# The residual's input rows: loaded a second time by DMA instead of turned by TensorE

## The chip, the cores and the metric

The kernel runs on one core of a Trainium2 chip. The metric is the device time of one execution in microseconds (us). The engines are TensorE (PE; PEld is its weight load), VectorE (DVE), ScalarE (ACT), GpSimd (POOL) and SyncE (SP); each runs its own list of instructions and waits on semaphores. SP only issues DMAs; POOL issues the indirect ones (gathers and scatters). All DMAs run on 16 DMA engines.

## The reference

N = 100000 nodes with D = 96 features, E = 25000 edges sorted by target, edge attributes of 32. The output is a graph layer with a residual sum and a layer norm:

```
def _egnn_conv(x, src, dst, edge_attr, W_msg, W_edge, W_root, b):
    msg = x[src] @ W_msg + edge_attr @ W_edge
    agg = jax.ops.segment_max(msg, dst, num_segments=x.shape[0])
    agg = jnp.where(jnp.isneginf(agg), 0.0, agg)
    return agg + x @ W_root + b
...
c1 = jax.nn.leaky_relu(_egnn_conv(X, src, dst, edge_attr, W1_msg, W1_edge, W1_root, b1))
c2 = jax.nn.leaky_relu(_egnn_conv(c1, src, dst, edge_attr, W2_msg, W2_edge, W2_root, b2))
...
x = _layernorm(x + _L0_gnn_ref(x, edge_index, edge_attr_32, ...), axis=-1)
```

## The kernel before

Most nodes have no incoming edge, so for them both layers are dense: c2 = leaky(leaky(x W1_root + b1) W2_root + b2), then x + c2 and the norm. The kernel computes this dense part for all rows, in 98 chunks of 1024 rows, and corrects the rows that edges reach afterwards. The edges are cut into 49 groups of 512. `x` lies in DRAM twice: `xrows`, in row order, and `xcols`, with the features as rows.

There are three stages, and every engine has its list for each, written by hand in slots (`slot_a`, `slot_b1`, `slot_b2`); semaphores tie them together. Tiles have two buffers, chosen by the parity of the slot.

- **Stage A**, 49 slots. A slot does one edge group and one dense chunk (0 to 48). POOL gathers the group's 512 target rows (XD) and 512 source rows (XG) out of `xrows`, four gathers of 128 rows each, after copying the indices. PE turns them, multiplies, DVE scans along the runs of equal targets, and the result goes as rows to `table1` in DRAM. Beside that PE looks up which source is itself a target (p_look), DVE and ACT count.
- **Stage B1**, 49 slots. A slot does one dense chunk (49 to 97) and gathers a group's aggregated source rows out of `table1` into XG, which SP stores to `agg_src`. Where a source is no target, the gather reads the table's one row of zeros.
- **Stage B2**, 49 slots: the second layer of the edge groups, the norm, and a scatter of the finished rows into the output.

A dense chunk: SP loads its columns into XT (`load_dense`, 96 x 1024). `h1_half` multiplies W1_root with a half (512 rows), ACT adds the bias into H1, DVE applies the leaky part (`leaky`, L855: it reads H1 twice), `c2_half` multiplies W2_root, ACT and DVE make C2. `x_half` turns the same half of XT back into rows, four transposes with the identity matrix into p_x in PSUM (in B1 into p_x and p_dst). DVE's `y_half` (L870) adds these to C2 and gives Y; `stats_half`, `mean_var_of`, `rstd_of` and `normalise` make the norm, and SP stores YN to the output.

In stage A PE's slot does the second `x_half` of a chunk early in the next slot, behind the look-up. In B1 the order on SP is: load the next chunk's columns, wait for the gather, store XG to `agg_src`, store a finished chunk.

Of the kernel before, what the change touches and what calls it, by code (L numbers as in the profile page):

```python
# [21 lines left out]
P = 128  # L22
# [47 lines left out]
def build(nc, xrows, xcols, ea_t, src_q, dst_q, dst_next_q, src_flat, dst_b, dst_prev_b, dst_shift_b,  # L70
          w1_msg, w1_edge, w1_root, b1, w2_msg, w2_edge, w2_root, b2, out):
    with ExitStack() as ctx:
# [66 lines left out]

        XT = sb("XT", [P, 2, CN])  # L140
        H1 = sb("H1", [P, 2, HN])
        C2 = sb("C2", [P, 2, HR, D])
# [32 lines left out]

        p_h1, p_c2, p_x = ps("p_h1"), ps("p_c2"), ps("p_x")
        p_src, p_dst, p_msg, p_row, p_look = ps("p_src"), ps("p_dst"), ps("p_msg"), ps("p_row"), ps("p_look")
# [7 lines left out]
        buckets_in = sem("buckets_in")  # L185
        xt_in = sem2("xt_in")
        ea_in = sem2("ea_in")
        run_in = sem2("run_in")
# [37 lines left out]
        h1_leaky = sem("h1_leaky")  # L226
        x_turned = sem("x_turned")
        c2_mm = sem("c2_mm")
# [60 lines left out]
        def _(sp):  # L289
# [21 lines left out]
            def load_dense(c):  # L311
                if c.past(1):
                    sp.wait_ge(x_turned, c.n * 2 - 2)
                sp.dma_start(XT[0:D, c.par, :], xcols[:, bass.ds(c.n * CN, CN)]).then_inc(xt_in[c.par], 16)

            def load_marks(s, g):
# [42 lines left out]

            load_dense(Step(0, 0))  # L360
            load_sources(Step(0, 0))

            def slot_a(s):
                g, c = s.shift(-1), s.shift(-3)
                if s.within(G):
                    load_marks(s, s)
                    load_attributes(s, s)
                if c.within(G):
                    store_dense(c, False)
                if g.within(G):  # L370
                    store_root(g)
                if s.within(G):
                    if s.past(0):
                        load_sources(s)
                    else:
                        load_dense(s.shift(1))
                if g.within(G):
                    store_rows(g)
                if s.within(G):
                    keep_targets(s)  # L380
                if g.within(G):
                    store_z1(g)
                if s.within(G) and s.past(0):
                    load_dense(s.shift(1))

            run_slots(sp, slot_a, 2, 3)

            def slot_b1(g):
                c = g.shift(G)
                if g.within(G - 1):  # L390
                    load_dense(c.shift(1))
                if g.within(G):
                    sp.wait_ge(xg_in[c.par], (c.turn + 1) * 16 * Q)
                    sp.dma_start(agg_src[bass.ds(g.n, 1), :, :].rearrange("g p f -> p (g f)"),
                                 XG[:, c.par, :, :].rearrange("p q f -> p (q f)")).then_inc(agg_out[c.par], 16)
# [105 lines left out]
        def _(pe):  # L501
# [17 lines left out]

            def x_half(c, h, to=(p_x, p_x)):  # L520
                pe.wait_ge(xt_in[c.par], (c.turn + 1) * 16)
                if to[0] is not to[1]:
                    pe.wait_ge(y_sum, c.n * 2 + h - 1)
                elif c.past(0) or h:
                    pe.wait_ge(y_sum, c.n * 2 + h)
                for r in range(HR):
                    last = pe.transpose(to[h][:, r * D:(r + 1) * D],  # L527
                                        XT[0:D, c.par, h * HN + r * P:h * HN + (r + 1) * P], ident[0:D, 0:D])
                last.then_inc(x_turned, 1)

            def c2_half(c, h):
# [24 lines left out]
            def slot_a(s):  # L556
# [7 lines left out]
                if g.within(G):  # L564
                    pe.wait_ge(geq_ready, g.n + 1)
                    pe.wait_ge(look_set, 1)
                    look_up(g, 0)
                    x_half(g, 1)
                if s.within(G):
# [14 lines left out]
                if s.within(G):  # L584
                    pe.wait_ge(xdt_ready, s.n + 1)
                    pe.matmul(p_dst[0:D, :], wr1[:], XDT[:, s.par, :], start=True, stop=True).then_inc(rootd_mm, 1)
                    x_half(s, 0)
                    pe.wait_ge(scanned, s.n + 1)
# [9 lines left out]

            h1_banks, c2_banks, x_banks = (p_h1, p_src), (p_c2, p_row), (p_x, p_dst)
            pe.wait_ge(root_act, G)  # L600
# [19 lines left out]
            def slot_b1(s):  # L620
                c = s.shift(G)
                for h in (0, 1):
                    h1_half(c, h, h1_banks)
                x_half(c, 0, x_banks)
                for h in (0, 1):
                    c2_half_b1(s, c, h)
                x_half(c, 1, x_banks)

# [180 lines left out]
        def _(dve):  # L809
# [54 lines left out]

            def y_half(c, h, bank=p_x):
                dve.wait_ge(c2_leaky, c.n * 2 + h + 1)
                dve.wait_ge(x_turned, c.n * 2 + h + 1)
                if h == 0 and c.past(1):
                    dve.wait_ge(y_ready, c.n - 1)
                dve.tensor_tensor(Y[:, c.par, h * HR:(h + 1) * HR, :], rows4(bank), C2[:, h, :, :], ALU.add)\  # L870
                   .then_inc(y_sum, 1)
# [98 lines left out]

            c2_banks, x_banks = (p_c2, p_row), (p_x, p_dst)
            dve.sem_inc(y_ready_v, G)

            def slot_b1(s):
# [10 lines left out]
                if s.within(G):  # L985
                    c2_half(c, 0, c2_banks[0])
                    c2_half(c, 1, c2_banks[1])
                    y_half(c, 0, x_banks[0])
                if s.shift(-1).within(G):
                    rstd_of(b)  # L990
                if s.within(G):
                    stats_half(c, 0)
                    y_half(c, 1, x_banks[1])

# [137 lines left out]
```

## Time before and its profile

| | |
|---|---|
| median of 3 runs | 1270.53 us (1270.45 to 1271.17) |
| the profiled execution | 1271.98 us, span 1270.1 us |
| mean granted TensorE clock | 0.905 of full speed |
| busy: PE, DVE, ACT, POOL | 989.0, 960.2, 797.2, 829.0 us |
| DMA | 230.52 MB, mean 181 GB/s |
| SP's DMA queue, POOL's DMA queue | 193.61 MB, 36.72 MB |

The span runs from the first to the last instruction. Busy time is the time in which an engine worked on an instruction, and doesn't say what it was worth: an engine may be busy on something nobody waits for. A wait is put down to what ended last before the waiting instruction began. "issue" is idle time for which the profile shows no other cause.

### The profile page before, as it was taken

The numbers are of one execution on the slowest core, as the hardware profiler recorded it, in microseconds if no ns is written. First come the engines' busy times: TensorE is split into PE (matmuls) and PEld (weight loads), VectorE is DVE, ScalarE is ACT, GpSimd is POOL, SyncE is SP. The second block draws the span as 40 slices with busy tenths as digits, with TensorE's granted clock in tenths as the row PEclk, the third lists the DMA queues.
The fourth block names the chain that finished last, engine by engine and source line by source line (L and its number), as shares of the span: only waits on it lengthen the run. The fifth ranks groups of instructions, "written<-read, shape, count | busy, mean of one in ns | idle before, by whom it ended". The sixth has DMA issues, their size and how long they took to land.

```text
span 1270.1 us, 28709 instructions
## 1 busy us (share of the span) xinstructions
PE 989.0 (78%) x5883; PEld 689.6 (54%) x5883; DVE 960.2 (76%) x3864; ACT 797.2 (63%) x2114; POOL 829.0 (65%) x939
## 2 busy tenths in 40 slices
PE   3888789788788888897688878787786777777772
PEld 2545555555455555554465656565554666665661
DVE  5868868778778788687576767677766888898893
ACT  2868768777678778687375656566554455554552
POOL 6777767777677767771655555565651577776775
PEclk9988878988888888798898889899997999999996
DMA  4767767877777777675677878787886555665660
GB/s 120 225 191 216 227 190 213 238 204 210 219 199 210 221 209 222 198 217 165 103 178 158 172 148 159 149 155 172 155 151 185 165 173 183 184 188 177 186 194 28
DMA packets 124775, 230.52 MB, mean 181 GB/s; under 512 B 26727, under 2 KB 53294, under 8 KB 124757
## 3 DMA queue, kind: packets, MB, share of 16 engines
q1 hardware_dynamic: 99668, 193.61, 47.9%
q0 software_dynamic: 25088, 36.72, 21.2%
q14 instruction: 14, 0.11, 0.0%
q8 instruction: 5, 0.08, 0.0%
HBM read 135.65 MB, written 86.80 MB: 175 GB/s over the span
## 4 chain that ended last, share of the span: by engine, by line
DMA 19%; issue 13%; DVE 8%; PE 5%; POOL 4%; DVEq 1%; ACT 1%; POOLq 1%; SPq 0%; ACTq 0%
DMA XG<-table,idx_s 11%; DMA agg_src<-XG 6%; POOL XG L440 4%; DVE SC L917 2%; DMA out_rows<-OUTR,idx_o 2%; PE p_row L649 2%; DVE STE L1049 1%; PE p_row L651 1%; PE p_row L650 1%; DVE YE L1041 1%; DVE CE L1036 1%; DVE MVE L1056 1%; ACT CE L802 1%; DMA XG<-agg_src 0%; POOL out_rows L491 0%
## 5 line engine op out<-in xcount | busy, mean ns | idle before, releaser
L440 POOL DMA_INDIRECT XG<-table,idx_s x196 | 198.3, 1012 | 149.0 <-DMA agg_src<-XG 80.0
L491 POOL DMA_INDIRECT out_rows<-OUTR,idx_o x196 | 199.6, 1018 | 99.8 <-issue 87.3
L708 ACT ACTIVATE YN<-Y,NM,RS 128x96 f32<-128x96 f32 x686 | 260.9, 460 | 6.0 <-DVE NM L897 3.5
L440 POOL DMA_INDIRECT XD<-in_xrows,idx_d x196 | 198.6, 1013 | 95.8 <-issue 50.4
L517 PE MATMUL p_h<-XT,wr 128*96 128x512 f32 x294 | 187.9, 726 | 77.7 <-DMA XT<-in_xcols 77.6
L440 POOL DMA_INDIRECT XG<-in_xrows,idx_s x196 | 200.0, 1020 | 59.7 <-issue 57.3
L855 DVE SCALAR_TENSOR_TENSOR H<-H 96x512 f32<-96x512 f32 x147 | 100.1, 681 | 101.8 <-ACT H L754 92.8
L870 DVE TENSOR_TENSOR Y<-p_x,C 128x384 f32<-128x384 f32 x147 | 80.7, 549 | 123.5 <-PE p_x L527 123.5
L553 PE MATMUL p_src<-ident,XG 128*96 128x128 f32 x392 | 69.6, 307 | 96.3 <-DMA XG<-in_xrows,idx_s 89.7
L879 DVE BATCH_NORM_STATS2 ST<-Y 128x6 f32<-128x96 f32 x784 | 143.1, 243 | 0.4 <-DVE Y L870 0.3
L649 PE MATMUL p_row<-wr,HDR 128*128 128x96 f32 x392 | 80.2, 287 | 58.4 <-DVE SC L917 58.4
L785 ACT ACTIVATE OUTR<-YE,NME,RSE 128x96 f32 (+1 forms) x196 | 75.5, 456 | 79.2 <-DVE NME L1031 79.2
L917 DVE TENSOR_TENSOR_SCAN SC<-RUN,SC,p_msg 96x512 f32<-96x512 f32 x96 | 121.7, 1268 | 1.5
L553 PEld LDWEIGHTS p_src<-ident,XG 128*96 128x96 f32 x392 | 48.5, 141 | 129.9 <-issue 122.5
L517 PEld LDWEIGHTS p_h<-XT,wr 128*96 128x96 f32 x294 | 49.7, 194 | 119.7 <-issue 109.7
L756 ACT ACTIVATE H<-p_h,b1s 96x512 f32<-96x512 f32 x49 | 33.5, 683 | 124.6 <-PE p_h L517 124.6
L527 PEld LDWEIGHTS p_x<-ident,XT 96*128 96x128 f32 x588 | 72.9, 159 | 63.7 <-issue 63.2
L536 PE MATMUL p_c<-wr,H 128*128 128x96 f32 x784 | 102.3, 273 | 0.0
L649 PEld LDWEIGHTS p_row<-wr,HDR 128*128 128x128 f32 x392 | 60.2, 194 | 71.0 <-DVE SC L917 36.7
L536 PEld LDWEIGHTS p_c<-wr,H 128*128 128x128 f32 x784 | 95.3, 192 | 0.0
L863 DVE TENSOR_TENSOR C<-p_c,C 128x384 f32<-128x384 f32 x147 | 79.9, 543 | 12.2 <-ACT C L687 11.4
L681 ACT ACTIVATE H<-p_h,b1c 96x512 f32<-96x512 f32 x98 | 67.0, 684 | 27.5 <-PE p_h L517 27.5
(129 smaller groups left out, 2427.6 us busy)
## 6 DMA issues: line engine op xcount, KB each, us to landing
XT<-in_xcols SPq DMA_DIRECT2D x98, 384.0 KB
out_rows<-YN SPq DMA_DIRECT2D x98, 384.0 KB
RUN<-same_run SPq DMA_DIRECT2D x98, 192.0 KB
SB<-in_src_flat SPq DMA_DIRECT2D x49, 256.0 KB
YE<-XD SPq DMA_DIRECT2D x49, 192.0 KB, 2.7
root_src<-RT SPq DMA_DIRECT2D x49, 192.0 KB
table<-ROW SPq DMA_DIRECT2D x49, 192.0 KB
z_dst<-HD SPq DMA_DIRECT2D x49, 192.0 KB, 2.8
```

The source lines that it names most:

```text
L440: pool.indirect_dma_start(out=to[:, par, q, :], out_offset=None, in_=rows, in_offset=bass.IndirectOffsetOnAxis(ap=idx[:, par, q:q + 1], ax ...
L491: pool.indirect_dma_start(out=out, out_offset=bass.IndirectOffsetOnAxis(ap=idx_o[:, g.par, q:q + 1], axis=0), in_=OUTR[:, g.par, q, :], in ...
L517: pe.matmul(to[h][0:D, :], wr1[:], XT[:, c.par, h * HN:(h + 1) * HN], start=True, stop=True)\
L536: last = pe.matmul(p_c2[:, r * D:(r + 1) * D], H1[:, h, r * P:(r + 1) * P], wr2[:], start=True, stop=True)
L553: last = pe.transpose(to[0:D, q * P:(q + 1) * P], src[:, par, q, :], ident[:])
L649: pe.matmul(to, HDR[:, r.par, q * P:(q + 1) * P], wr2[:], start=True, stop=False)
L708: last = act.activation(YN[:, c.par, r, :], Y[:, c.par, r, :], ACT.Identity, bias=NM[:, c.par, r:r + 1], scale=RS[:, c.par, r:r + 1])
L855: return dve.scalar_tensor_tensor(out=t, in0=t, scalar=SLOPE, in1=t, op0=ALU.mult, op1=ALU.max)
L863: dve.tensor_tensor(C2[:, h, :, :], rows4(bank), C2[:, h, :, :], ALU.max).then_inc(c2_leaky, 1)
L870: dve.tensor_tensor(Y[:, c.par, h * HR:(h + 1) * HR, :], rows4(bank), C2[:, h, :, :], ALU.add)\
L879: last = dve.bn_stats(ST[:, r, :], Y[:, c.par, r, :])
L917: dve.tensor_tensor_scan(SC[0:D, s.par, :], RUN[:, s.par, :], p_msg[0:D, :], start, ALU.min, ALU.max)\
```

## The change

`x_half` goes, with its PSUM bank p_x and its semaphore. In its place SP loads each chunk's 1024 rows out of `xrows` into a new SBUF tile XR (two buffers of 128 x 768, 3 KB in each partition per chunk), right behind each load of columns, in stages A and B1. `y_half` adds XR and C2, both in SBUF now. The load of columns waits for `c2_mm` in place of `x_turned`, and the load of rows waits for the sums of the chunk two before (`y_sum`).

```
+        XR = sb("XR", [P, 2, R, D])
...
-        p_h1, p_c2, p_x = ps("p_h1"), ps("p_c2"), ps("p_x")
+        p_h1, p_c2 = ps("p_h1"), ps("p_c2")
...
             def load_dense(c):
                 if c.past(1):
-                    sp.wait_ge(x_turned, c.n * 2 - 2)
+                    sp.wait_ge(c2_mm, c.n * 2 - 2)
                 sp.dma_start(XT[0:D, c.par, :], xcols[:, bass.ds(c.n * CN, CN)]).then_inc(xt_in[c.par], 16)
+
+            def load_rows(c):
+                if c.past(1):
+                    sp.wait_ge(y_sum, c.n * 2 - 2)
+                sp.dma_start(XR[:, c.par, :, :].rearrange("p r f -> p (r f)"),
+                             xrows[bass.ds(c.n * CN, CN), :].rearrange("(p r) f -> p (r f)", p=P)).then_inc(xr_in[c.par], 16)
...
                 if s.within(G) and s.past(0):
                     load_dense(s.shift(1))
+                    load_rows(s.shift(1))
...
-            def x_half(c, h, to=(p_x, p_x)):
-                pe.wait_ge(xt_in[c.par], (c.turn + 1) * 16)
...
-                last.then_inc(x_turned, 1)
...
-            def y_half(c, h, bank=p_x):
+            def y_half(c, h):
                 dve.wait_ge(c2_leaky, c.n * 2 + h + 1)
-                dve.wait_ge(x_turned, c.n * 2 + h + 1)
+                if h == 0:
+                    dve.wait_ge(xr_in[c.par], (c.turn + 1) * 16)
                 if h == 0 and c.past(1):
                     dve.wait_ge(y_ready, c.n - 1)
-                dve.tensor_tensor(Y[:, c.par, h * HR:(h + 1) * HR, :], rows4(bank), C2[:, h, :, :], ALU.add)\
+                dve.tensor_tensor(Y[:, c.par, h * HR:(h + 1) * HR, :], XR[:, c.par, h * HR:(h + 1) * HR, :],
+                                  C2[:, h, :, :], ALU.add)\
                    .then_inc(y_sum, 1)
```

PE's list in a slot of stage A, before, from the turn of the gathered sources (p_src) to the turn of the targets (p_dst):

```order
L553 MATMUL p_src<-ident,XG 96x128 x4
L516 REGISTER_ALU
L517 MATMUL p_h<-XT,wr 96x512
L542 ISA
L547 MATMUL p_look<-steps_hi,GEQ 128x197
L548 MATMUL p_look<-steps_lo,GEQ 128x197
L547 MATMUL p_look<-steps_hi,GEQ 128x197
L548 MATMUL p_look<-steps_lo,GEQ 128x197
L521 REGISTER_ALU
L525 REGISTER_ALU
L527 MATMUL p_x<-ident,XT 128x96 x4
L574 MATMUL p_msg<-XS,wm 96x512
```

and the same place with the change (line numbers of the changed kernel):

```order
L553 MATMUL p_src<-ident,XG 96x128 x4
L527 REGISTER_ALU
L528 MATMUL p_h<-XT,wr 96x512
L542 ISA
L547 MATMUL p_look<-steps_hi,GEQ 128x197
L548 MATMUL p_look<-steps_lo,GEQ 128x197
L547 MATMUL p_look<-steps_hi,GEQ 128x197
L548 MATMUL p_look<-steps_lo,GEQ 128x197
L569 REGISTER_ALU
L573 MATMUL p_msg<-XS,wm 96x512
```

The four transposes into p_x are gone from between the look-up and the message product; the second set, ahead of the turn into p_row, goes in the same way.

SP's list in a slot of stage B1 before, with the semaphores that each waits for (x_turned counts the transposes, xg_in the gathers, y_ready the norms):

```order
L314 ISA [waits x_turned]
L314 DMA XT<-in_xcols 96x1024
L393 ISA
L394 ISA [waits xg_in1]
L394 DMA agg_src<-XG 128x384
L328 REGISTER_ALU
L331 ISA [waits y_ready_v,y_ready]
L331 DMA out_rows<-YN 128x768
```

and with the change:

```order
L315 ISA [waits c2_mm]
L315 DMA XT<-in_xcols 96x1024
L320 ISA [waits y_sum]
L320 DMA XR<-in_xrows 128x768
L404 ISA
L405 ISA [waits xg_in1]
L405 DMA agg_src<-XG 128x384
L335 REGISTER_ALU
L338 ISA [waits y_ready_v,y_ready]
L338 DMA out_rows<-YN 128x768
```

One more load and one more wait (y_sum) stand between the load of columns and the store of gathered rows.

## Rows read from the trace of the kernel before

**Rows 1.** Windows, stages A and B1: us, busy by engine, clock, DMA share, GB/s

```profile
100.00:500.00 400.00, 339.92 (x1842) 216.22 (x1841) 308.30 (x1265) 301.54 (x854) 290.05 (x342) 0.87 0.74 212
612.00:960.00 348.00, 272.33 (x1659) 197.71 (x1660) 244.69 (x1153) 206.45 (x507) 202.15 (x237) 0.90 0.80 159
```

**Rows 2.** POOL's groups, 40 to 575 us: count, busy us, mean ns, idle and releasers

```profile
L440 POOL DMA_INDIRECT XD<-in_xrows,idx_d x184 | 186.3, 1012 | 90.2 <-issue 46.6 <-POOL idx_d L450 42.7 <-PE p_src L553 0.9
L440 POOL DMA_INDIRECT XG<-in_xrows,idx_s x182 | 185.4, 1019 | 55.5 <-issue 53.6 <-PE p_dst L553 1.8
L449 POOL COPY idx_s<-srci 128x4 int32 (+1 forms) x45 | 12.6, 279 | 0.1
L450 POOL COPY idx_d<-dsti 128x4 int32 (+1 forms) x45 | 9.4, 210 | 0.0
```

**Rows 3.** Timeline of POOL in stage A: start us, us, instruction

```profile
307.97 0.19 POOL L449 COPY idx_s<-srci 128x4 int32 x1
...
309.24 1.31 POOL L440 DMA_INDIRECT XD<-in_xrows,idx_d  x1 [0.96 <-POOL idx_d L450]
...
313.46 1.00 POOL L440 DMA_INDIRECT XD<-in_xrows,idx_d  x1 [0.30 <-issue]
...
319.67 0.20 POOL L449 COPY idx_s<-srci 128x4 int32 x1
```

**Rows 4.** Waits of DVE, 40 to 575 us: total us, times, longest

```profile
DVE Y L870 <- PE p_x L527: 118.3, 24, 6.2
```

**Rows 5.** Waits of PE, 40 to 575 us

```profile
PE p_src L553 <- DMA XG<-in_xrows,idx_s: 79.7, 24, 4.3
```

**Rows 6.** Waits of SP's queue, 612 to 960 us

```profile
SPq L394 <- DMA XG<-table,idx_s: 257.4, 48, 10.5
```

**Rows 7.** Chain of work in B1: start us, us, what

```profile
780.38 6.52 DMA XG<-table,idx_s
...
787.06 4.86 DMA agg_src<-XG
```

**Rows 8.** Groups of the whole span, the transposes into p_x

```profile
L527 PE MATMUL p_x<-ident,XT 96*128 96x96 f32 x588 | 82.8, 269 | 0.0
```

**Rows 9.** Timeline of the last group of stage A, PE

```profile
583.57 0.84 PE L527 MATMUL p_x<-ident,XT 96*128 96x96 f32 x4
...
589.59 0.49 PE L527 MATMUL p_x<-ident,XT 96*128 96x96 f32 x4
```

**Rows 10.** Timeline in stage B2, DVE's sum YE and POOL's scatters

```profile
1104.21 0.98 POOL L491 DMA_INDIRECT out_rows<-OUTR,idx_o  x1 [0.30 <-issue]
...
1106.68 0.55 DVE L1041 TENSOR_TENSOR YE<-YE,CE 128x384 f32 x1
1106.78 1.30 POOL L491 DMA_INDIRECT out_rows<-OUTR,idx_o  x1 [0.30 <-issue]
```

**Rows 11.** Timeline of DVE in stage A

```profile
308.98 0.68 DVE L855 SCALAR_TENSOR_TENSOR H<-H 96x512 f32<-96x512 f32 x1
...
313.36 0.56 DVE L870 TENSOR_TENSOR Y<-p_x,C 128x384 f32<-128x384 f32 x1
```

**Rows 12.** DMA queues, 612 to 960 us: packets, MB, share of 16 engines

```profile
q0 software_dynamic: 6024, 9.26, 42.2%
q1 hardware_dynamic: 18800, 46.02, 37.5%
```

**Rows 13.** DMA queue of POOL, 100 to 500 us

```profile
q0 software_dynamic: 8710, 13.41, 16.4%
```

**Rows 14.** Timeline of SP's queue in B1

```profile
779.74 0.35 SPq L314 DMA_DIRECT2D XT<-in_xcols  x1
...
788.37 0.35 SPq L314 DMA_DIRECT2D XT<-in_xcols  x1
...
792.68 0.33 SPq L394 DMA_DIRECT2D agg_src<-XG  x1
```

**Rows 15.** Waits of POOL, 612 to 960 us

```profile
POOL XG L440 <- DMA agg_src<-XG: 80.0, 27, 5.6
```

More of the change, by code:

```diff
@@ L186, in build @@
         xt_in = sem2("xt_in")
+        xr_in = sem2("xr_in")
         ea_in = sem2("ea_in")
@@ L226, in build @@
         h1_leaky = sem("h1_leaky")
-        x_turned = sem("x_turned")
         c2_mm = sem("c2_mm")
@@ L360, in _ @@
             load_dense(Step(0, 0))
+            load_rows(Step(0, 0))
             load_sources(Step(0, 0))
@@ L384, in slot_a @@
                     load_dense(s.shift(1))
+                    load_rows(s.shift(1))
             run_slots(sp, slot_a, 2, 3)
@@ L391, in slot_b1 @@
                     load_dense(c.shift(1))
+                    load_rows(c.shift(1))
                 if g.within(G):
@@ L518, in h1_half @@
                   .then_inc(h1_mm, 1)
-            def x_half(c, h, to=(p_x, p_x)):
-                pe.wait_ge(xt_in[c.par], (c.turn + 1) * 16)
[L522 to L528, printed above, removed]
-                last.then_inc(x_turned, 1)
             def c2_half(c, h):
@@ L567, in slot_a @@
                     look_up(g, 0)
-                    x_half(g, 1)
                 if s.within(G):
@@ L586, in slot_a @@
                     pe.matmul(p_dst[0:D, :], wr1[:], XDT[:, s.par, :], start=True, stop=True).then_inc(rootd_mm, 1)
-                    x_half(s, 0)
                     pe.wait_ge(scanned, s.n + 1)
@@ L596, in _ @@
             run_slots(pe, slot_a, 1, 1)
-            h1_banks, c2_banks, x_banks = (p_h1, p_src), (p_c2, p_row), (p_x, p_dst)
+            h1_banks, c2_banks = (p_h1, p_src), (p_c2, p_row)
             pe.wait_ge(root_act, G)
@@ L623, in slot_b1 @@
                     h1_half(c, h, h1_banks)
-                x_half(c, 0, x_banks)
                 for h in (0, 1):
                     c2_half_b1(s, c, h)
-                x_half(c, 1, x_banks)
             run_slots(pe, slot_b1, 1, 0)
@@ L969, in normalise_b1 @@
                 last.then_inc(y_ready_v, 1)
-            c2_banks, x_banks = (p_c2, p_row), (p_x, p_dst)
+            c2_banks = (p_c2, p_row)
             dve.sem_inc(y_ready_v, G)
@@ L987, in slot_b1 @@
                     c2_half(c, 1, c2_banks[1])
-                    y_half(c, 0, x_banks[0])
+                    y_half(c, 0)
                 if s.shift(-1).within(G):
@@ L992, in slot_b1 @@
                     stats_half(c, 0)
-                    y_half(c, 1, x_banks[1])
+                    y_half(c, 1)
             dve.wait_ge(sg_counted, 2 * G)
```

## The prediction

> **What bounds the kernel now.** I first cut the span into its stages by the busy times in windows [rows 1]. In stage A (up to about 580 us) no engine is full by its busy time, the DMA engines move 212 GB/s at a share of 0.74, and GpSimd (POOL) is busy 290 of 400 us. That share misleads, so the second view is POOL's groups of instructions in stage A [rows 2]: what it waited for outside itself (turns on TensorE) comes to 0.9 + 1.8 us in 535 us. All other gaps are its own: 0.30 us between two gathers and about 0.9 us behind its index copies. The timeline agrees: one copy of source indices starts at 307.97, the next at 319.67, so a group takes 11.70 us [rows 3], and 49 of these are 573 us. POOL's eight gathers and two copies are the clock of stage A. The reader is to see that the two largest waits there are followers: VectorE (DVE) sat 118.3 us before the residual sum, for a transpose [rows 4], but TensorE (PE) itself sat 79.7 us for gathered rows [rows 5], which is POOL again.
>
> Stage B1 (about 604 to 965 us) has another bound. SyncE's queue waited 257.4 us in it for the gather out of the table [rows 6]. The chain of work alternates between that gather, which lands 6.52 us behind its last issue, and the store of what it brought, 4.86 us [rows 7]; then POOL may fill that buffer again. So B1 is a loop over two buffers that runs through DMA. Stage B2 loads no dense columns and nothing in it is edited.
>
> **What goes away.** 784 transposes go, 588 of one form at 0.27 us by their matmuls [rows 8] and 196 of the other. In stage A they are work of an engine that waits for POOL; in B1 PE is not in the loop of gather, store and gather. DVE's 118.3 us [rows 4] will be found again ahead of its next operation that needs PE's output, the leaky of H, whose first half waits for the same gathered rows. I cost both at nothing, with POOL's 11.70 us per group as the cover. The one place where PE and DVE are waited for is the seam: POOL begins B1 only when the last group's counts are done. On PE's way there stand two sets of transposes, of 0.84 and 0.49 us [rows 9]. **Seam: -1.3 us.**
>
> **What comes in on POOL's side.** The sum Y read PSUM and SBUF; it now reads two SBUF tiles. Its own time stays: the same sum in stage B2 from two SBUF tiles takes 0.55 us [rows 10], the one from PSUM 0.56 [rows 11]. But the traces show what such an operand pair does to POOL. The scatter that began at 1106.78, 0.10 us into that two-SBUF sum, took 1.30 us where the one before, at 1104.21, took 0.98 [rows 10]. In stage A the gather at 309.24, begun inside the leaky of H (SBUF twice, 308.98 to 309.66), took 1.31; the gather at 313.46, begun inside today's Y out of PSUM, took 1.00 [rows 3, 11]. So today's Y doesn't hold POOL, and the changed one should. The Trainium skill's page "SBUF — State Buffer", section "Who interferes with whom", says that a VectorE instruction with two SBUF inputs contends with a GpSimd instruction that reads SBUF, and that the second to issue blocks fully. The rows agree on the contention; the full block would have been 0.45 us at 1106.78 where the row shows 0.32, and by the larger figure the term for stage A below would be 8 x 0.45 / 0.32 = 11 us.
>
> Price: 98 sums in stage A of 0.55 us, and POOL reads indices ten times in 11.70 us, so 98 x 0.55 x 10 / 11.70 = 46 sums meet a read, by half their length, 0.275 us: 12.7 us. The same reckoning can be tried on the leaky of H, which does this already: two per group at 0.68 us, over 45.7 groups in 535 us, gives 18 us. What POOL's groups show above the usual 1.00 us per gather and 0.19 per copy [rows 3] is 184 x 0.012 + 182 x 0.019 + 45 x 0.09 + 45 x 0.02 = 10.6 us [rows 2], 0.6 of it. I take 0.6 of 12.7: **stage A +8 us**, right on the path. Bounds: 0, if the sums fall into POOL's gaps; 98 x 0.55 = 54, if each blocks a whole length. In B1 POOL reads five times per 7.25 us (48 waits for a gather in 348 us [rows 6]), so the same sum gives 98 x 0.55 x 5 / 7.25 x 0.275 x 0.6 = 6.1 us, of which I take half, since every second set of gathers is off the chain: **B1 +3 us**.
>
> **What comes in on the DMA engines.** Each chunk gets a second load of 0.393 MB, 98 in all, 38.5 MB. SyncE's queue used 37.5% of B1's 348 us for 46.02 MB [rows 12], 2.84 us of all 16 engines per MB, so a load is 1.12 us. In stage A that raises the share from 0.74 by 1.12 / 11.70 to 0.84. Gathers will land somewhat later; PE, which sat 79.7 us for them, passes some of that on, and POOL needs PE's turns only two groups later, with 2.7 us of waits now. PE also loses the set of transposes ahead of its turns. I take 0, covered by that slack; without the cover it would be 49 x 1.12 = 55 us.
>
> In B1 the share is 0.80 and a slot 7.25 us, so the engines are idle 1.45 us of it, more than the 1.12. That is no proof that it fits. The gathers' queue takes 42.2% of B1 for 9.26 MB [rows 12], 15.9 us per MB, where in stage A it needs 16.4% of 400 us for 13.41 MB, 4.9 us per MB [rows 13]. So in B1 gather packets spend three times as long, and not on their bytes; some of that time may be shared with another load. Then the place of the new load: it is issued behind the column load, and the store that follows comes 7.3 us after that (779.74 to 787.06) or 4.3 us after it (788.37 to 792.68), in turn [rows 7, 14]. The store that the chain waits for is the first kind, when the new load should be through. The other kind meets it, but POOL waits for a store 27 times in 48 slots only [rows 15], so much of that delay is covered. Bounds: 0, and 48 x 1.12 = 54 us, if each load stretches its slot by its whole length. I take a quarter, since one load in two meets the chain's transfers and they overlap in part: **B1 +13 us**. SyncE now waits for the sums of the chunk before ahead of the new load; behind that wait stand the store of the gathered rows and the store of results. In B1 the sums are done at about the time of the issue and SyncE then waits 5.4 us a slot for the gather anyway, so that wait costs 0; it would cost what it exceeds those 5.4 us by. The column load's new condition, c2_mm, is met a slot's part earlier than the transposes were; nothing waits for it to be earlier, so it is worth 0.
>
> Sum: -1.3 + 8 + 3 + 13 = +22.7 us. The profiled execution took 1271.98 us around a span of 1270.1; the median of the runs is 1270.53, so I add to that: 1293 us. About 0.2% (2.5 us) is what a measurement of this kernel can tell from no change.
>
> **Rivals.**
> 1. The loads hide in B1. If an engine takes gather and load packets in turn, a gather packet waits for at most one load packet, and the new load only lengthens a queue that nobody on the chain waits for. For it: the 7.3 us gap. Against: the share of 0.80. Time: 1270.5 - 1.3 + 8 + 3 = 1280. The Trainium skill's page "DMA: Bandwidth & Descriptors", section "Queues, rings and completion order", says that engines go round the queues packet by packet, which is this mechanism; no row here shows the turns.
> 2. The DMA engines become B1's bound: each load adds its 1.12 us. For it: the share would come to 0.95. Time: 1270.5 - 1.3 + 8 + 3 + 54 = 1334.
> 3. No change: the sums fall beside POOL's reads and the loads hide, 1269 to 1273. Against it stand the 10.6 us that POOL already loses to two-SBUF operations.
> 4. Faster: at the seam the freed DVE and PE shorten the last group by more than the transposes. DVE's longest single wait for them is 6.2 us [rows 4]. If all of that came off the last group, the loads hid and POOL's reads cost nothing, the time would be 1264; it decides only if loads and reads together cost under 6 us. Against it: POOL, which sets when the last group's rows arrive, gets no earlier.
>
> **How the numbers follow.** Forecast (1284 to 1315) 0.50; rival 1 (1273 to 1284) 0.20; rival 2 (above 1315) 0.13; rival 3 0.10; rival 4 0.07. Slower by over 0.2% is 0.83, within it 0.10, faster 0.07. The range 1272 to 1332 leaves out rival 4, most of rival 3 and the upper half of rival 2, about 2 in 10.
>
> **What would show it.** In the changed profile stage A should last about 8 us longer, POOL's gathers there should average 1.03 us or more with several at 1.2 to 1.4, and those must begin inside Y. DVE's wait before Y should be gone and stand before H. The DMA share should come near 0.83 in A and 0.85 to 0.92 in B1, and B1 should grow by some 16 us, with stores that land later than now. B2 should keep its length. I am wrong if stage A is no longer paced by POOL, if B1 keeps its length or grows by over 40 us, or if Y waits for the new load.

## The result, and the profile after

The changed kernel takes 1325.32 us (median of 4 runs, 1321.2 to 1325.78) where the kernel before took 1270.78 us beside it: a ratio of 1.0415, 95% interval 1.0387 to 1.0443. It is slower, as forecast, but by 54.5 us where 22.7 were forecast.

Where the time went is read first from the gathers, whose first and last start mark the stages. The tile XG of the kernel before (count, shortest/median/longest ns, first and last start):

```profile
L440 POOL DMA_INDIRECT XG<-in_xrows,idx_s x196: 992/997/1477, 10.9 to 577.2; - x196
L440 POOL DMA_INDIRECT XG<-table,idx_s x196: 992/997/1522, 604.1 to 961.2; - x196
```

and of the changed kernel:

```profile
L451 POOL DMA_INDIRECT XG<-in_xrows,idx_s x196: 992/997/1542, 10.8 to 597.0; - x196
L451 POOL DMA_INDIRECT XG<-table,idx_s x196: 991/999/1477, 623.9 to 1015.4; - x196
```

Stage A ends 19.8 us later (577.2 to 597.0). From there to B1's first gather it is 26.9 us in both. B1 grows from 357.1 to 391.5, by 34.4 us. What follows (B2) is 1.0 us shorter. 19.8 + 34.4 - 1.0 = 53.2, which is the difference of the profiled spans, 1323.3 - 1270.1. So two stages hold all of it.

Windows of the changed kernel, stage A and the whole of B1, with the columns of [rows 1]:

```profile
100.00:500.00 400.00, 310.18 (x1532) 186.45 (x1530) 304.83 (x1239) 295.03 (x837) 294.76 (x330) 0.86 0.82 239
624.00:1015.00 391.00, 272.73 (x1328) 181.16 (x1327) 249.73 (x1181) 213.17 (x515) 216.22 (x243) 0.82 0.91 190
```

and of the kernel before, the whole of B1 (a little wider than in [rows 1]):

```profile
604.00:961.00 357.00, 279.27 (x1710) 202.94 (x1710) 251.28 (x1181) 210.30 (x514) 208.84 (x243) 0.90 0.78 156
```

In A the DMA share rose from 0.74 to 0.82, in B1 from 0.78 to 0.91. In A the engine that became busier is POOL (290.05 to 294.76 us) though it got through fewer instructions (342 to 330). Its groups between 40 and 575 us, which answer to [rows 2]:

```profile
L451 POOL DMA_INDIRECT XD<-in_xrows,idx_d x176 | 196.5, 1117 | 85.7 <-issue 43.0 <-POOL idx_d L461 40.9 <-PE p_src L553 1.8
L451 POOL DMA_INDIRECT XG<-in_xrows,idx_s x176 | 179.7, 1021 | 53.6 <-issue 53.0 <-PE p_dst L553 0.6
```

POOL still waits for nobody outside itself (1.8 and 0.6 us), so it still sets the pace. But one of its target gathers now takes 1117 ns where it took 1012 ns. Four per slot and 49 slots make 196 x 0.105 = 20.6 us, which is stage A's 19.8. The timeline shows where a gather becomes long. POOL in two successive slots (start, length in us):

```profile
304.78 1.28 POOL L451 DMA_INDIRECT XD<-in_xrows,idx_d  x1 [0.90 <-POOL idx_d L461]
306.36 0.99 POOL L451 DMA_INDIRECT XD<-in_xrows,idx_d  x1 [0.30 <-issue]
...
318.56 1.16 POOL L451 DMA_INDIRECT XD<-in_xrows,idx_d  x1 [0.30 <-issue]
320.02 1.27 POOL L451 DMA_INDIRECT XD<-in_xrows,idx_d  x1 [0.30 <-issue]
```

and DVE's four sums in the same slots:

```profile
303.05 0.54 DVE L867 TENSOR_TENSOR Y<-XR,C 128x384 f32<-128x384 f32 x1
...
304.63 0.54 DVE L867 TENSOR_TENSOR Y<-XR,C 128x384 f32<-128x384 f32 x1
...
318.31 0.54 DVE L867 TENSOR_TENSOR Y<-XR,C 128x384 f32<-128x384 f32 x1
...
319.88 0.54 DVE L867 TENSOR_TENSOR Y<-XR,C 128x384 f32<-128x384 f32 x1
```

All three long gathers began inside a sum. What was left of the sum then was 0.39, 0.29 and 0.40 us, and the gather was longer than 1.00 by 0.28, 0.16 and 0.27: each time the rest of the sum less 0.11 to 0.13. The reading that fits these rows is that a gather comes to its index early, reads it from SBUF, and stands until the sum is over.

Between 30 and 575 us the trace has 57 gathers over 1.04 us that end so behind a sum (the rest of the sum less 0.10 to 0.14 us, every time), 17.0 us in all, and four lengthened index copies beside a sum, 1.1 us. These are 61 of the 91 sums and 18.1 us, or 19.5 us over all 98 sums: nearly all of A's 19.8. In each slot the two sums differ: the second was met in 41 of 45 slots, the first in 20 of 46. Six of the gathers began 0.16 to 0.26 us ahead of the sum and stood to its end all the same, so when exactly in its run a gather reads is not settled:

```profile
126.64 1.58 POOL L451 DMA_INDIRECT XD<-in_xrows,idx_d  x1 [0.30 <-PE p_src L553]
```

```profile
126.81 0.54 DVE L867 TENSOR_TENSOR Y<-XR,C 128x384 f32<-128x384 f32 x1
```

VectorE's and PE's waits between 40 and 575 us, which answer to [rows 4] and [rows 5]: the wait ahead of Y is gone and has come back ahead of H, and PE waits more for gathered rows than before (79.7 us).

```profile
DVE H L851 <- ACT H L677: 124.1, 26, 6.2
```

```profile
PE p_src L553 <- DMA XG<-in_xrows,idx_s: 113.8, 26, 5.6
```

In B1 (624 to 1015 us) the queues of the changed kernel, with the columns of [rows 12], and what was issued (KB each, median us from issue to landing):

```profile
q1 hardware_dynamic: 25674, 64.77, 49.8%
q0 software_dynamic: 6184, 9.52, 40.8%
...
XR<-in_xrows SPq DMA_DIRECT2D x47, 384.0 KB, 6.1
...
agg_src<-XG SPq DMA_DIRECT2D x48, 192.0 KB, 4.2
```

The new load is 6.1 us under way, in a slot of 391.5 / 49 = 8.0 us. The store of gathered rows lands after 4.2 us; before, over its own B1:

```profile
agg_src<-XG SPq DMA_DIRECT2D x48, 192.0 KB, 3.1
```

So POOL waits longer for that store than the 80.0 us of [rows 15]:

```profile
POOL XG L451 <- DMA agg_src<-XG: 106.0, 27, 6.1
```

The chain of work, summed by what stands in it, gives the sizes. Before (604 to 961 us), then after (624 to 1015 us):

```profile
by line: DMA XG<-table,idx_s 38.7%; issue 24.9%; DMA agg_src<-XG 20.3%; POOL XG L440 13.6%; POOLq L440 0.6%; POOL idx_s L471 0.4%; SPq L394 0.4%; POOLq L281 0.4%; POOLq L471 0.4%; POOLq L472 0.3%; POOLq L478 0.2%; POOLq L475 0.0%; POOLq L47
```

```profile
by line: DMA XG<-table,idx_s 37.6%; DMA agg_src<-XG 23.4%; issue 23.1%; POOL XG L451 13.5%; POOLq L451 0.6%; POOL idx_s L482 0.5%; SPq L405 0.3%; POOLq L482 0.3%; POOLq L282 0.3%; POOLq L483 0.2%; POOLq L489 0.2%; POOLq L481 0.1%; POOLq L48
```

By the lengths of the windows (357 and 391 us): the store went from 72 to 91 us, the gather's landing from 138 to 147, POOL's gather instructions from 49 to 53. That is 32 of the 34 us, and most of it is the two transfers of the loop themselves taking longer.

The trace shows which load the store meets. SP's queue around one store of this chain, and that store's piece of the chain:

```profile
797.04 0.36 SPq L405 DMA_DIRECT2D agg_src<-XG  x1
...
798.94 0.35 SPq L320 DMA_DIRECT2D XR<-in_xrows  x1
```

```profile
797.04 4.63 DMA agg_src<-XG
```

The load of rows for the next slot is issued 1.9 us behind the store, while the store is under way. It is so for all 19 stores of the chain: the next load comes 1.9 to 3.7 us behind them, and they last 4.82 us on average, where the 18 in the chain before lasted 4.03. The load ahead of them was mostly through: 14 of the 19 were issued more than 6.1 us, its median landing, behind it.

SP's new wait for the sums cost little: 19.7 us in 18 times, at a place where it sits 243.2 us for the gather anyway.

```profile
SPq L405 <- DMA XG<-table,idx_s: 243.2, 48, 10.0
SPq L320 <- DVE Y L867: 19.7, 18, 2.3
```

### The profile page after: what moved, and what is told of

It reads as the page before. It is cut to its first block, busy times and chain, and to the rows that moved or that the text cites. A ratio compares the mean times of both kernels' runs of the same rounds, so it can differ in the third digit from the quotient of the medians.

```text
span 1323.3 us, 27172 instructions
## 1 busy us (share of the span) xinstructions
PE 954.0 (72%) x5099; PEld 633.5 (48%) x5099; DVE 961.7 (73%) x3864; ACT 800.3 (60%) x2114; POOL 858.0 (65%) x939
## 4 chain that ended last, share of the span: by engine, by line
DMA 20%; issue 12%; DVE 8%; PE 5%; POOL 5%; DVEq 1%; ACT 1%; POOLq 1%; SPq 0%; ACTq 0%
DMA XG<-table,idx_s 11%; DMA agg_src<-XG 7%; POOL XG L451 4%; DVE SC L915 2%; PE p_row L645 2%; PE p_row L647 2%; PE p_row L646 2%; DMA out_rows<-OUTR,idx_o 1%; DVE STE L1047 1%; DVE YE L1039 1%; DVE CE L1034 1%; ACT CE L798 1%; DVE MVE L1054 1%; POOL out_rows L502 0%; DMA XG<-agg_src 0%
## 5 line engine op out<-in xcount | busy, mean ns | idle before, releaser
L451 POOL DMA_INDIRECT XG<-table,idx_s x196 | 205.8, 1050 | 173.1 <-DMA agg_src<-XG 106.0
L451 POOL DMA_INDIRECT XD<-in_xrows,idx_d x196 | 218.1, 1113 | 95.0 <-issue 48.4
L528 PE MATMUL p_h<-XT,wr 128*96 128x512 f32 x294 | 196.2, 756 | 115.3 <-DMA XT<-in_xcols 115.3
L502 POOL DMA_INDIRECT out_rows<-OUTR,idx_o x196 | 200.1, 1021 | 98.2 <-issue 84.7
L867 DVE TENSOR_TENSOR Y<-XR,C 128x384 f32<-128x384 f32 x196 | 106.3, 542 | 0.0
L715 ACT ACTIVATE XS<-p_src 96x512 f32<-96x512 f32 x49 | 29.0, 591 | 117.1 <-PE p_src L553 117.1
L614 PEld LDWEIGHTS p_c<-w12x,XT 128*128 128x128 f32 x392 | 70.2, 216 | 49.1 <-ACT H L752 37.5
L859 DVE TENSOR_TENSOR C<-p_c,C 128x384 f32<-128x384 f32 x147 | 80.0, 544 | 13.0 <-ACT C L683 10.9
```

The source lines that it names most:

```text
L451: pool.indirect_dma_start(out=to[:, par, q, :], out_offset=None, in_=rows, in_offset=bass.IndirectOffsetOnAxis(ap=idx[:, par, q:q + 1], ax ...
L502: pool.indirect_dma_start(out=out, out_offset=bass.IndirectOffsetOnAxis(ap=idx_o[:, g.par, q:q + 1], axis=0), in_=OUTR[:, g.par, q, :], in ...
L528: pe.matmul(to[h][0:D, :], wr1[:], XT[:, c.par, h * HN:(h + 1) * HN], start=True, stop=True)\
L859: dve.tensor_tensor(C2[:, h, :, :], rows4(bank), C2[:, h, :, :], ALU.max).then_inc(c2_leaky, 1)
L867: dve.tensor_tensor(Y[:, c.par, h * HR:(h + 1) * HR, :], XR[:, c.par, h * HR:(h + 1) * HR, :], C2[:, h, :, :], ALU.add)\
```

## The experiments

For every run the stages are read as above: the last source gather's start (A), from there to the first gather out of the table, B1 from its first to its last gather.

| kernel | median us | ratio (95%) | A ends | to B1 | B1 |
|---|---|---|---|---|---|
| before (profiled) | 1270.78 | | 577.2 | 26.9 | 357.1 |
| after | 1325.32 | 1.0415 (1.0387-1.0443) | 597.0 | 26.9 | 391.5 |
| loads_only | 1318.2 | 1.0348 (1.0283-1.0413) | 581.8 | 30.7 | 394.2 |
| operands_only | 1289.75 | 1.0138 (1.0082-1.0195) | 602.7 | 26.6 | 349.6 |
| sum_in_psum | 1314.91 | 1.0343 (1.0293-1.0393) | 576.4 | 30.6 | 394.4 |
| neither | 1267.7 | 0.9966 (0.9934-0.9999) | 573.6 | 26.3 | 353.8 |
| sums_adjacent | 1308.69 | 1.0312 (1.025-1.0374) | 578.9 | 29.7 | 386.6 |
| rows_behind_store | 1326.83 | 1.0425 (1.0382-1.0468) | 596.0 | 29.1 | 393.5 |
| half_loads | 1300.33 | 1.0243 (1.019-1.0295) | 578.7 | 29.2 | 375.7 |
| zero_rows_before | 1218.56 | 0.9572 (0.9535-0.9608) | 576.7 | 28.2 | 304.3 |
| zero_rows_after | 1248.63 | 0.9828 (0.9794-0.9862) | 590.9 | 25.2 | 311.9 |
| zero_rows_sum_in_psum | 1228.66 | 0.9658 (0.9615-0.9701) | 577.3 | 29.5 | 308.8 |
| h_from_psum | 1262.82 | 0.9917 (0.9874-0.9959) | 568.8 | 25.9 | 354.4 |
| h_from_psum_zero_rows | 1213.45 | 0.9526 (0.9475-0.9577) | 569.5 | 29.6 | 303.6 |

Each ratio is to the kernel before on the same chip; its median was 1269.52 beside loads_only, operands_only, sum_in_psum and neither, 1272.22 beside sums_adjacent, rows_behind_store, zero_rows_before and zero_rows_after, and 1274.39 beside the other four. One run of h_from_psum_zero_rows took 5218.9 us; its ratio is that of the other three, its median that of all four (1212.21 without it). The stages are those of the one profiled run of each kernel. Stages without an edit differ between these kernels by up to 6 us (B2 takes 307.9 to 313.9 us), so differences of that size in the table settle nothing.

### The two halves of the change

**loads_only**: the kernel before, with the loads.

```
+            load_dense(s.shift(1))
+            load_rows(s.shift(1))
...
                 dve.wait_ge(x_turned, c.n * 2 + h + 1)
+                if h == 0:
+                    dve.wait_ge(xr_in[c.par], (c.turn + 1) * 16)
```

> The kernel before, with the second load of each chunk's rows into XR added at the place where the change has it; the transposes stay, Y still adds the PSUM bank, and nothing reads XR (Y only waits for it). Theory (operands in stage A, loads in B1): POOL's last gather of stage A starts at 577 us as before, within 4 us, since no sum reads two SBUF tiles; B1 (first to last gather out of the table, 357 us before, 391 with the change) grows by about 27 us; total about 1297 us. Rival (the 20 us of stage A are the loads' too, by a DMA share of 0.82 there): stage A ends near 597 as with the change, total about 1317 us.

**operands_only**: the change with the loads of the first two chunks alone. From the third chunk on the sum adds stale rows in place of the chunk's own.

```
-                        load_rows(s.shift(1))
...
-                    load_rows(c.shift(1))
...
-                if h == 0:
-                    dve.wait_ge(xr_in[c.par], (c.turn + 1) * 16)
+                if h == 0 and not c.past(1):
+                    dve.wait_ge(xr_in[c.par], 16)
```

> The change with XR loaded for the first two chunks only: no second loads in the stages, Y adds two SBUF tiles (stale rows, so the residual is wrong from chunk 2 on), no transposes. Theory: POOL's gathers of targets average about 1.11 us as with the change (1.01 before), stage A's last gather starts near 597 us, B1 grows by 3 to 8 us; total about 1295 us. Rival (the loads make stage A longer): gathers average 1.01, stage A ends at 577, total about 1272 us.

**sum_in_psum**: the change, with the result of C2's leaky part in PSUM, so that Y reads PSUM and SBUF.

```
-                dve.tensor_tensor(C2[:, h, :, :], rows4(bank), C2[:, h, :, :], ALU.max).then_inc(c2_leaky, 1)
+                dve.tensor_tensor(rows4(at), rows4(bank), C2[:, h, :, :], ALU.max).then_inc(c2_leaky, 1)
...
-                                  C2[:, h, :, :], ALU.add)\
+                                  rows4(at), ALU.add)\
```

> The change with one thing undone: DVE writes the leaky result of C2 into the PSUM bank that the change freed (in B1 into two banks), so that Y reads XR in SBUF and one PSUM bank, and the whole result is computed. Loads as in the change, no transposes. Theory: stage A ends at 577 us within 5 us, its gathers average 1.01 to 1.02 us; B1 grows by 27 to 30 us over before; total about 1299 us. Rival (loads cost stage A): stage A ends near 595, total about 1318 us.

**neither**: no transposes, no loads, the sum out of a PSUM bank that was set to zero once, so that the residual is left out.

```
-            load_rows(Step(0, 0))
...
-                dve.tensor_tensor(Y[:, c.par, h * HR:(h + 1) * HR, :], XR[:, c.par, h * HR:(h + 1) * HR, :],
+                dve.tensor_tensor(Y[:, c.par, h * HR:(h + 1) * HR, :], rows4(p_x),
```

> No transposes, no second loads: Y adds a PSUM bank that was set to zero once, so the residual is left out. Both theories: stage A, B1 and B2 as before within 4 us, the seam about 1.3 us shorter by the transposes on its way, total 1267 to 1272 us. Were the transposes' going itself what costs (another phase of DVE against POOL), it would be above 1275 us.

The four split the change cleanly. With the operand pair and no loads, A ends at 602.7 and B1 is not longer (349.6). With the loads and no operand pair (sum_in_psum, loads_only) A ends at 576.4 and 581.8, and B1 takes 394. With neither, all is as before or a little shorter, so the transposes were worth some 4 us by the ratio (0.1 to 8 by its interval). POOL's target gathers in stage A say the same, first operands_only, then sum_in_psum (columns of [rows 2]):

```profile
L449 POOL DMA_INDIRECT XD<-in_xrows,idx_d x176 | 196.3, 1115 | 86.3 <-issue 43.1 <-POOL idx_d L459 40.9 <-PE p_src L551 2.1
```

```profile
L451 POOL DMA_INDIRECT XD<-in_xrows,idx_d x184 | 187.2, 1017 | 90.6 <-issue 46.6 <-POOL idx_d L461 37.9 <-PE p_dst L553 5.2
```

What I expected of loads_only and sum_in_psum missed: the loads took 37 us in B1, more than I held for likely in either; loads_only came near its rival's total, but not by its way, a later end of A. Of operands_only I expected B1 to grow by 3 to 8 us, and it didn't. That left two questions: why A's price is so near the most that the sums can take, and what sets B1's.

### Stage A: where the sums fall

**sums_adjacent**: the change, with the second sum ahead of the first half's statistics, in stage A alone.

```
                     y_half(s, 0)
                     c2_half(s, 1)
-                    stats_half(s, 0)
                     y_half(s, 1)
+                    stats_half(s, 0)
```

> The change with one edit in stage A: DVE's second sum of a chunk stands ahead of the statistics of the first half, so that the two sums begin about 0.95 us apart and not 1.58; all else as in the change. Theory P (the operand term was mis-sized because the sums don't fall at random: gathers begin every 1.30 us, and a sum 1.58 us behind another meets a read nearly always, 43 of 47 in the changed profile): fewer of the second sums meet a read, stage A's last gather at about 588 us in place of 597, total about 1315 us. Rival (random phases): no change of stage A, 594 to 600 us, total about 1325 us.

The same sums with the same operands in another order: A ends at 578.9, 18.1 us earlier than after. A target gather takes 1042 ns:

```profile
L451 POOL DMA_INDIRECT XD<-in_xrows,idx_d x184 | 191.8, 1042 | 90.3 <-issue 46.3 <-POOL idx_d L461 41.7 <-PE p_src L553 1.2
```

The timelines of DVE and of POOL show how it comes about. The second sum begins 1.04 us behind the first, not 1.58, and the gather at 314.32 falls between them:

```profile
313.58 0.54 DVE L867 TENSOR_TENSOR Y<-XR,C 128x384 f32<-128x384 f32 x1
314.04 0.55 DVE L859 TENSOR_TENSOR C<-p_c,C 128x384 f32<-128x384 f32 x1
314.62 0.56 DVE L867 TENSOR_TENSOR Y<-XR,C 128x384 f32<-128x384 f32 x1
```

```profile
313.03 0.99 POOL L451 DMA_INDIRECT XD<-in_xrows,idx_d  x1 [0.31 <-issue]
314.32 1.00 POOL L451 DMA_INDIRECT XD<-in_xrows,idx_d  x1 [0.30 <-issue]
```

POOL's gathers follow each other every 1.30 us, and DVE's order in the slot is fixed, so how often a sum meets an index read depends on its place: counted as above, the second sum now meets one in 1 of 47 slots, where it did in 41 of 45, the first in 27 of 47. Together they hold POOL for 7.3 us in place of 18.1. That is not all of the gain: the leaky of H, whose lines the edit leaves alone, holds POOL for 4.7 us here, where it did for 10.4 after and 10.9 before. Its place had moved too.

**h_from_psum**: the kernel before, with the leaky part of H out of PSUM (the other operation on two SBUF tiles). PE's next product into that bank then waits for the leaky part.

```
-                act.activation(H1[0:D, h, :], p_h1[0:D, :], ACT.Identity, bias=b1c[:]).then_inc(h1_act, 1)
+                act.activation(H1[0:D, h, :], p_h1[0:D, :], ACT.Identity, bias=b1l[:], scale=SLOPE).then_inc(h1_act, 1)
...
-                leaky(H1[0:D, h, :]).then_inc(h1_leaky, 1)
+                dve.scalar_tensor_tensor(out=H1[0:D, h, :], in0=p_h1[0:D, :], scalar=b1c[:], in1=H1[0:D, h, :],
+                                         op0=ALU.add, op1=ALU.max).then_inc(h1_leaky, 1)
```

> The kernel before with one thing changed that the change doesn't touch: the leaky of H takes its larger operand from PSUM (ScalarE writes the scaled copy, VectorE takes the maximum of it and of the PSUM bank plus bias), so that stage A has no VectorE operation on two SBUF tiles in its dense chunk. Theory P (a VectorE operation on two SBUF tiles holds GpSimd's index reads): the 10.6 us that POOL's gathers and copies lost in stage A go, so stage A ends at 567 to 571 us and the total is 1261 to 1264 us. Rival (POOL loses that time to something else, or the PSUM bank held longer delays TensorE): stage A ends at 575 us or later, total 1268 us or more.

A ends at 568.8, 8.4 us earlier than before, and POOL's gathers come down to the usual length:

```profile
L441 POOL DMA_INDIRECT XD<-in_xrows,idx_d x184 | 184.4, 1002 | 90.2 <-issue 44.4 <-POOL idx_d L451 42.7 <-PE p_src L554 3.0
L441 POOL DMA_INDIRECT XG<-in_xrows,idx_s x184 | 184.0, 1000 | 56.1 <-issue 54.5 <-PE p_dst L554 1.5
```

So the mechanism holds in both directions: an operand pair added costs, one taken away pays.

### Stage B1: place, bytes or the gathers' own slowness

**rows_behind_store**: the change, with B1's load of rows behind the store of gathered rows.

```
                     load_dense(c.shift(1))
-                    load_rows(c.shift(1))
                 if g.within(G):
...
+                if g.within(G - 1):
+                    load_rows(c.shift(1))
```

> The change with one edit in B1: the load of rows is issued behind the store of gathered rows (and ahead of the store of results) in place of ahead of it. Stage A as in the change. Theory Q (the load costs by standing in SyncE's queue ahead of the store that the chain waits for; its median landing went from 3.1 to 4.2 us): the landing goes back to about 3.1 us, B1 from 391 to about 370 us, total about 1304 us. Rival S (the DMA engines are nearly full, share 0.91, so the load's engine time counts wherever it stands): B1 stays at 385 to 395 us, total 1320 to 1326 us.

B1 takes 393.5 us, as after: that the load stands ahead of the store is not the cause. Here the load is issued some 0.5 us behind the store, so that the two still run side by side; no run keeps them apart.

**half_loads**: loads_only with half the rows in each load.

```
-                sp.dma_start(XR[:, c.par, :, :].rearrange("p r f -> p (r f)"),
-                             xrows[bass.ds(c.n * CN, CN), :].rearrange("(p r) f -> p (r f)", p=P)).then_inc(xr_in[c.par], 16)
+                sp.dma_start(XR[0:P // 2, c.par, :, :].rearrange("p r f -> p (r f)"),
+                             xrows[bass.ds(c.n * CN, CN // 2), :].rearrange("(p r) f -> p (r f)", p=P // 2)).then_inc(xr_in[c.par], 16)
```

> The kernel before with the second load added, transposes kept, as in loads_only, but each load brings only the first half of the chunk's rows (64 partitions of 3 KB, 0.197 MB in place of 0.393). What is loaded is not used. Theory S (DMA engine time that the gathers leave over): the price goes with the bytes, so B1 grows by about half of the 37 us that whole loads took: first to last gather of B1 370 to 380 us, total about 1294 us. Rival (a fixed price for each load: its issue, its place in the queue, the wait ahead of it): B1 388 to 396 us as with whole loads, total about 1316 us. Stage A within 5 us of before by both.

B1 takes 375.7 us: 18.6 over before, half of loads_only's 37.1. The price goes with the bytes, though the DMA share is only 0.87 (608 to 983 us). The total came 6 us over what I expected; beside this run the kernel before stood at 1274.39, and A ended 1.5 us later than there.

**zero_rows_before** and **zero_rows_after**: the kernel before, and the change, with 128 rows of zeros in `table1` where there was one. Edges whose source is no target now gather one of 128 rows, by their partition in the gather, instead of all the same one.

```
-        table1 = nc.dram_tensor("table1", [EP + 1, D], F32).ap()
+        table1 = nc.dram_tensor("table1", [EP + P, D], F32).ap()
...
-            chain(dve.tensor_scalar(last[:], edge_i[:], float(-EP), None, ALU.add))
+            chain(dve.tensor_scalar(last[:], edge_i[:], zidx[:], None, ALU.subtract))
```

> The kernel before with 128 rows of zeros at the table's end in place of one; a source that is no target reads the zero row of its own partition, by an index column given as an input. The whole result is computed. Theory Z (the gathers out of the table are slow in B1 because most of their rows are one and the same row): POOL's queue falls from 42% of B1 to under 25%, the gather's landing from about 6 to under 4 us, B1 from 357 us towards POOL's own 49 x 6.2 = 304 us, total about 1222 us. Rival (the gathers are slow because of the loads and stores beside them): B1 stays at 350 us or more, total above 1262 us.

> The change with the 128 zero rows. Stage A about 20 us longer than before, as in the change. Theory S with Z: with fast gathers the DMA engines have room, the second load costs B1 under 10 us more than the same kernel without the change needs, and the total lies 20 to 32 us above the zero-rows kernel without the change (about 1245 us). Rival Q (the load costs by its place in the queue whatever the gathers do): 45 to 60 us above it.

The kernel before becomes 54 us faster (1272.22 to 1218.56), 52.8 of it in B1 (357.1 to 304.3). The gathers bring the same bytes, but their queue takes 13.5% of 304 us in place of 42.2% of 348 [rows 12], and the DMA share falls to 0.60. The queues of zero_rows_before in B1 and its window (columns of [rows 12] and [rows 1]):

```profile
q1 hardware_dynamic: 18784, 46.02, 46.7%
q0 software_dynamic: 6176, 9.50, 13.5%
```

```profile
605.00:909.00 304.00, 258.04 (x1716) 193.97 (x1715) 251.01 (x1181) 209.90 (x516) 211.46 (x243) 0.97 0.60 183
```

Its chain in B1 hardly holds a transfer any more; POOL's own issuing is the pace:

```profile
by line: issue 49.1%; POOL XG L442 41.5%; POOL idx_s L473 4.0%; POOLq L442 1.4%; DMA XG<-table,idx_s 1.3%; POOLq L473 0.8%; POOLq L282 0.8%; POOLq L474 0.5%; POOLq L480 0.5%; POOLq L477 0.3%; POOLq L472 0.0%
```

In this B1 the change costs 311.9 - 304.3 = 7.6 us, not 34.4. (The profiled execution of zero_rows_after took 1240.79 us, the shortest of its runs, 8 us under their median; zero_rows_sum_in_psum below is profiled within 1.2 us of its median and shows 4.5 us.) The window of zero_rows_after and POOL's wait for the store there (106.0 us after):

```profile
616.00:928.00 312.00, 248.95 (x1322) 168.94 (x1322) 247.22 (x1172) 211.25 (x512) 216.02 (x243) 0.92 0.78 237
```

```profile
POOL XG L453 <- DMA agg_src<-XG: 14.5, 12, 1.7
```

The DMA engines move 237 GB/s there at a share of 0.78, where after they moved 190 GB/s at 0.91 (624 to 1015 us). So it was not the bytes that filled them. Two things changed for the load there: the engines have room, and POOL's issuing, no longer the transfers, paces the loop, so that a later landing is covered. The run doesn't part the two.

**zero_rows_sum_in_psum**: the change with both costs taken away, the edits of zero_rows_after and of sum_in_psum together.

```
+        table1 = nc.dram_tensor("table1", [EP + P, D], F32).ap()
...
+                                  rows4(at), ALU.add)\
```

> The change, with both suspected costs taken away: the table has 128 rows of zeros instead of one, and C2 lies in PSUM, so that the sum has one SBUF operand. Theory Z with P and S: stage A ends near 577 us as before, B1 takes about 312 us as in zero_rows_after, total about 1232 us, which is 17 us under zero_rows_after and 10 to 14 us over zero_rows_before (what the loads still cost). Rival (with spread zero rows the rest of stage A's excess, 14 us over zero_rows_before, belongs to the loads): stage A ends near 590 us and the total stays at 1245 to 1250 us.

A ends at 577.3, B1 takes 308.8: with the pair and the slow gathers gone, 1228.66 us is left, 10 us above zero_rows_before by the medians. Even then the change doesn't pay.

**h_from_psum_zero_rows**: the transposes kept, no second load, both finds applied (the edits of h_from_psum and zero_rows_before).

```
+        table1 = nc.dram_tensor("table1", [EP + P, D], F32).ap()
...
+                dve.scalar_tensor_tensor(out=H1[0:D, h, :], in0=p_h1[0:D, :], scalar=b1c[:], in1=H1[0:D, h, :],
```

> The kernel before with 128 rows of zeros in the table and the leaky of H out of PSUM, transposes kept and no second load. If the two gains add: 1218.6 us (zero_rows_before) less 8 to 10, so 1208 to 1212 us. If stage A doesn't gain from the leaky of H: 1217 to 1221 us.

A ends at 569.5 and B1 takes 303.6, so each gain is there in its stage. The total of 1213.45 us, 0.9526 of the time before, is the lowest here; its interval overlaps that of zero_rows_before, so the second gain is shown by the stage more than by the total.

## Why the prediction was wrong in size

- **Bounds of the stages: right.** POOL paces A, gather and store pace B1; both are so after the change.
- **Seam, -1.3 us: not seen.** 26.9 us in both. With neither loads nor pair it is 26.3, but the other kernels' 25.2 to 30.7 us are too far apart to tell 1.3.
- **"I take 0.6 of 12.7: stage A +8 us": this step failed.** Measured: 19.8 us, of which the pair makes all that the runs can tell (597.0 less sum_in_psum's 576.4 is 20.6). The mechanism was right and shown; the term was mis-sized, since I let the sums fall at random, 46 of 98 on a read, at half their length, and scaled that by what the leaky of H lost, 0.6. By the trace after, the sums held POOL in 61 of 91 cases, 0.30 us each, where the forecast had 46 of 98 at 0.6 x 0.275 = 0.165 us. The 0.6 was no property of the hold: in the kernel before 34 of 93 leaky operations on H met a read and held POOL for 0.32 us each, near half their length; they met few because of where they stand in the slot. Carried over to a sum that stands elsewhere, the factor was wrong. The prediction set against its rows the rule of the Trainium skill's page "SBUF — State Buffer", section "Who interferes with whom", that the shared ports are an exclusive lock, so that the later of two contending instructions blocks fully. It took 0.32 us of 0.45 for less than a full block. The rows after agree with the rule better than I then read it: 0.28 of 0.39, 0.16 of 0.29 and 0.27 of 0.40 us lack the same 0.11 to 0.13 as that row.
- **B1 operands, +3 us: none seen.** operands_only's B1 is 7.5 us shorter than before, and after's 2.9 shorter than sum_in_psum's: neither shows a cost, and why the first is so much shorter is open. POOL's gathers there do grow (to 1050 ns of 1012), but they are not B1's pace while transfers are. With POOL as the pace the pair could show; 311.9 - 308.8 = 3.1 us is all that there is of it, too little to tell.
- **"I take a quarter, since one load in two meets the chain's transfers and they overlap in part: B1 +13 us": this step failed too.** Measured: 34.4 us, 0.64 of the bound of 54. The overlap was wrong. I looked at the load ahead of the chain's store, which was mostly through, and overlooked the next one behind it, which ran beside all 19 stores of the chain; a load under way for 6.1 of 8.0 us meets the gathers as well. What counted was an earlier sentence, which I wrote and did not use: "That is no proof that it fits." The engines' busy time grew from 0.78 x 357 = 278 us to 0.91 x 391 = 356, by 78 us, 64 of them in SP's queue (36.5% of 357 us to 49.8% of 391), so that each of the 47 loads took some 1.4 us of it (an estimate, 64 / 47) and not 1.12. Of the 79 us that the engines were idle before, 44 were taken up, and 34 us made the stage longer. Rival 2 came nearest, as the price goes with each load's time. But the engines are idle for 0.09 of B1 even so, and at half the bytes, with a share of 0.87, half the price stays: the transfers lengthen each other before the engines are full.
- **Loads in A, 0: near enough.** sum_in_psum ends A at 576.4, loads_only at 581.8, around before's 577.2.
- **SP's new wait, 0: right by rows_behind_store**, where it stands behind the store and the time is the same.
- **Rivals.** Rival 1 (the loads hide) falls with the table as it is; with spread zero rows it nearly holds. The packet turns that the Trainium skill's page "DMA: Bandwidth & Descriptors", section "Queues, rings and completion order", tells of would let a new load delay others by little; in B1 the store's landing went from 3.1 to 4.2 us, so whatever the turns are, here they don't keep a load off the chain. Rivals 3 and 4 fall by the time.
- **The signs named**: DMA shares of 0.82 and 0.91 (0.83, 0.85 to 0.92 named), gathers at 1117 and 1021 ns, most of the long ones begun inside Y, later stores, B2 unchanged: as written. A's 8 and B1's 16 us were not.

Why gathers that mostly fetch one row again and again hold the engines nearly four times as long (15.9 and 4.3 us per MB) is open. The runs show that it is the repetition, since bytes, gathers and issues stayed; nothing in the trace shows where in the memory the time goes.

## What to carry to other kernels

Where GpSimd sets the pace, look for every VectorE operation with two SBUF operands, and price one more by its place among POOL's reads, not by a factor from another operation; one operand in PSUM takes it away, and another order took most of it (18.1 to 7.3 us). Before moving work from an engine to DMA, ask of each queue how many us it needs per MB: here the gathers' queue, at three times its figure in stage A (15.9 against 4.9 us per MB), held the engines with something other than bytes, and a load that fitted by bytes then didn't fit. That queue was also the thing to mend first: it was worth 53 us, and the turns on PE, which the change was to take away, some 4.

## What the runs showed of the hardware

- Gathers most of whose rows are one and the same DRAM row: 16 us of the engines' time per MB in B1 (42.2% of 348 us for 9.26 MB, [rows 12]), 4.3 us per MB with 128 rows in turn (13.5% of 304 us for 9.50 MB).
- A gather whose index read meets a VectorE sum on two SBUF tiles stands until the sum is over: 1.10 to 1.69 us in place of 1.00, ending always 0.86 to 0.90 us behind the sum. With one of the operands in PSUM the mean is 1017 ns, against 1117. The tensor_scalar into GEQ, which turns a 128x512 int32 tile in SBUF into bf16, does it too: between 30 and 575 us three gathers before and four after end so behind it, 0.7 and 0.8 us in all.
- TensorE's mean granted clock in B1 was 0.90 before, 0.82 after and 0.97 in zero_rows_before, with PE busy for 279 of 357, 273 of 391 and 258 of 304 us. PE isn't in the chains of B1 above, and no run shows that the clock moved the time.
